# Row maxima of the last attention layer from the high parts only, four heads at a time, at the head of each step

## The edit

The maxima of the other three blocks are made as those of the first: a group is one tile of 128 queries against one chunk of 512 keys for four heads, four products of 32 partitions each, in the four row tiles of TensorE, from the high parts. VectorE takes the maxima of two heads in one instruction over two banks. There are 24 groups; group 0 goes between the last projections, group s + 1 at the head of step s. A step on TensorE becomes: group, value products of two steps before, row of maxima for the next block, denominators, scores; before it was scores and maxima by turns, value products of one step before, denominators. The banks outside the value and denominator sums form three pairs: a group takes two of the pairs, the scores of a step two heads in each of two pairs. The row for the next block is turned and copied at the last step of a block (`ROWS_AT` 7, was 5).

```diff
-RING3 = 3
...
-STEP_MAX = SINGLES // NT
-LEAD = 4
-MAX_FIRST = 4
-PV_BANK, DEN_BANK, MAX_BANK = 3, 4, 5
-MAX_BANKS = 3
+BLOCK_GROUPS = NCH * TCH
+MAX_GROUPS = (BLK - 1) * BLOCK_GROUPS
+PV_BANK, DEN_BANK, PROJ_BANK = 2, 3, 6
+BANK_PAIRS = ((0, 1), (4, 5), (6, 7))
...
-ROWS_AT = 5
+ROWS_AT = NT - 1
...
-        UNIT_BANKS = (0, 1, 0, 1, 0, 1, 0, 1, 0, 1, 7, 4)
+        UNIT_BANKS = (0, 1, 0, 1, 0, 1, 0, 1, 0, 4, 5, 3)
...
+        def max_pair(group, of):
+            return BANK_PAIRS[(group - 1 + of) % len(BANK_PAIRS)]
+
+        def ring_bank(kind, of, hd):
+            if kind == "rows":
+                return PROJ_BANK if of == BLK - 1 else ring_bank("score", NT * of - 1, 0)
+            if of + 1 >= MAX_GROUPS:
+                return (0, 1, 4, 5)[hd]
+            return (*BANK_PAIRS[(of + 2) % len(BANK_PAIRS)], *BANK_PAIRS[of % len(BANK_PAIRS)])[hd]
...
-            def row_max3(c):
...
-                if c >= MAX_BANKS:
-                    pe.wait_ge(max3_done, c - MAX_BANKS + 1)
-                mm(max_bank(c), stacks[g][0][0:ST, ch, hd, tile(t)], stacks[g][1][0:ST, half, hd, :], start=True, stop=True).then_inc(max3_made, 1)
+            def group_maxima(group):
+                n, t, half = 1 + group // BLOCK_GROUPS, group % BLOCK_GROUPS // NCH, group % NCH
+                g, ch = n // NCH, n % NCH
+                if group == 0:
...
+                else:
+                    pe.wait_ge(max3_done, 2 * group)
+                    if group == 1:
+                        pe.wait_ge(unit_full, qk_before(len(UNITS) - 1))
+                    else:
+                        pe.wait_ge(ring3_free, ring("score", group - 2, 1)[0] + 1)
...
+                for hd in range(HG):
+                    rows = slice(D * hd, D * (hd + 1))
+                    ins = mm(banks[:, max_pair(group, hd // 2)[hd % 2], :], qk3[g][0][0][rows, tile(ch * TCH + t)], qk3[g][1][0][rows, chunk(half)],
+                             start=True, stop=True)
+                    if hd % 2:
+                        ins.then_inc(max3_made, 1)
...
+                if hd == 2 and s + 1 < MAX_GROUPS:
+                    pe.wait_ge(max3_done, 2 * (s + 1) + 1)
                 mm(dst, stacks[g][1][0:ST + 1, jt // TCH, hd, tile(jt % TCH)], stacks[g][0][0:ST + 1, ch, hd, :], start=True, stop=True).then_inc(ring3_full, 1)
...
+            convolve3(len(UNITS) - LATE)
+            group_maxima(0)
+            for n in range(len(UNITS) - LATE + 1, len(UNITS)):
                 convolve3(n)
-            for c in range(maxima_before(0)):
-                row_max3(c)
             for s in range(STEPS3):
                 n, jt = s // NT, s % NT
-                maxima = list(maxima_by(s))
+                if s + 1 < MAX_GROUPS:
+                    group_maxima(s + 1)
+                if s >= 2:
+                    weigh3(s - 2)
+                if jt == ROWS_AT and n + 1 < BLK:
+                    turn_max3(n + 1)
+                for g in sums_at(s - 1):
+                    denominators(g)
                 for hd in range(HG):
                     score3(s, hd)
-                    for c in maxima[hd:hd + 1]:
-                        row_max3(c)
-                for c in maxima[HG:]:
-                    row_max3(c)
-                if s:
-                    weigh3(s - 1)
-                for g in sums_at(s):
-                    denominators(g)
-                if jt == ROWS_AT and n + 1 < BLK:
-                    turn_max3(n + 1)
+            weigh3(STEPS3 - 2)
...
-            def row_max3(c):
...
-                nc.vector.tensor_reduce(half_max[:, n % 2, m // NCH, m % NCH:m % NCH + 1], max_bank(c), AX_X, ALU.max).then_inc(max3_done, 1)
+            def group_maxima(group):
...
+                for of in range(2):
+                    dve.wait_ge(max3_made, 2 * group + of + 1)
+                    first = max_pair(group, of)[0]
+                    nc.vector.tensor_reduce(of_heads[:, 2 * of:2 * of + 2, t], banks[:, first:first + 2, :], AX_X, ALU.max).then_inc(max3_done, 1)
```

More of the change, by code:

```diff
@@ L49 @@
 STEPS3 = BLK * NT
-RING3 = 3
 PB3 = 5
 PAIRS = HG * TCH
-SINGLES = NCH * PAIRS
-STEP_MAX = SINGLES // NT
-LEAD = 4
-MAX_FIRST = 4
-PV_BANK, DEN_BANK, MAX_BANK = 3, 4, 5
-MAX_BANKS = 3
+BLOCK_GROUPS = NCH * TCH
+MAX_GROUPS = (BLK - 1) * BLOCK_GROUPS
+PV_BANK, DEN_BANK, PROJ_BANK = 2, 3, 6
+BANK_PAIRS = ((0, 1), (4, 5), (6, 7))
 SUM_AT = 4
@@ L298, in build @@
         for _s in range(STEPS3):
-            if _s % NT == ROWS_AT + 1 and _s // NT + 1 < BLK:
+            if _s % NT == ROWS_AT and _s // NT + 1 < BLK:
                 RING.append(("rows", _s // NT + 1, 0))
             RING += [("score", _s, hd) for hd in range(HG)]
+        def max_pair(group, of):
[6 more added lines that the diff above has]
+            return (*BANK_PAIRS[(of + 2) % len(BANK_PAIRS)], *BANK_PAIRS[of % len(BANK_PAIRS)])[hd]
+        RING_BANK = [ring_bank(*use) for use in RING]
         def ring(*use):
@@ L309, in ring_before @@
             return max((n + 1 for n in range(use) if RING_BANK[n] == RING_BANK[use]), default=0)
[L311 to L328, removed]
         def row_bank(n):
@@ L334, in proj_bank @@
         def proj_bank(t):
-            return banks[:, MAX_BANK + 1 + t, :]
+            return banks[:, PROJ_BANK + t, :]
         def rows_turned(n):
@@ L723, in first_maxima @@
                         ins.then_inc(first_made, 1)
-            def row_max3(c):
-                n, m = 1 + c // SINGLES, c % SINGLES
-                hd, t, half = m // (NCH * TCH), m // NCH % TCH, m % NCH
+            def group_maxima(group):
+                n, t, half = 1 + group // BLOCK_GROUPS, group % BLOCK_GROUPS // NCH, group % NCH
                 g, ch = n // NCH, n % NCH
[L730 to L738, removed]
-                    pe.wait_ge(first_done, 2 * NCH * TCH)
-                if max_bank_number(c) == UNIT_BANKS[len(UNITS) - 2] and c < MAX_BANKS:
-                    pe.wait_ge(unit_full, qk_before(len(UNITS) - 1))
-                if c >= MAX_BANKS:
-                    pe.wait_ge(max3_done, c - MAX_BANKS + 1)
-                mm(max_bank(c), stacks[g][0][0:ST, ch, hd, tile(t)], stacks[g][1][0:ST, half, hd, :], start=True, stop=True).then_inc(max3_made, 1)
+                if group == 0:
+                    pe.wait_ge(first_done, 2 * NCH * TCH)
+                    pe.wait_ge(unit_hi, len(UNITS) - LATE)
+                    pe.wait_ge(unit_full, qk_before(len(UNITS) - LATE))
+                else:
[4 more added lines that the diff above has]
+                        pe.wait_ge(ring3_free, ring("score", group - 2, 1)[0] + 1)
+                if group == BLOCK_GROUPS:
+                    pe.wait_ge(unit_hi, len(UNITS))
+                for hd in range(HG):
[4 more added lines that the diff above has]
+                        ins.then_inc(max3_made, 1)
             def turn_max3(n):
@@ L756, in score3 @@
                 if jt == 0 and hd == 0:
[L757 to L762, removed]
+                    if STACKS[POOL_STACK] == ("q", g, (ch,)):
+                        pe.wait_ge(pool_stacked, 3 * POOL_HEADS * DMA)
+                    pe.wait_ge(*stack_of("q", g, ch))
+                    for key_chunk in range(NCH):
+                        pe.wait_ge(*stack_of("k", g, key_chunk))
                     pe.wait_ge(ones_placed, g + 1)
@@ L768, in score3 @@
                     pe.wait_ge(ring3_free, before)
-                if use == four_from:
-                    pe.wait_ge(max3_done, (BLK - 1) * SINGLES)
+                if hd == 2 and s + 1 < MAX_GROUPS:
+                    pe.wait_ge(max3_done, 2 * (s + 1) + 1)
                 mm(dst, stacks[g][1][0:ST + 1, jt // TCH, hd, tile(jt % TCH)], stacks[g][0][0:ST + 1, ch, hd, :], start=True, stop=True).then_inc(ring3_full, 1)
@@ L816, in project @@
                 elif t == 0:
-                    pe.wait_ge(max3_done, (BLK - 1) * SINGLES)
+                    pe.wait_ge(max3_done, 2 * MAX_GROUPS)
+                    pe.wait_ge(*rows_copied(BLK - 1))
                 for group in groups:
@@ L846, in _ @@
             turn_max3(0)
-            for n in range(len(UNITS) - LATE, len(UNITS)):
+            convolve3(len(UNITS) - LATE)
+            group_maxima(0)
+            for n in range(len(UNITS) - LATE + 1, len(UNITS)):
                 convolve3(n)
-            for c in range(maxima_before(0)):
-                row_max3(c)
             for s in range(STEPS3):
                 n, jt = s // NT, s % NT
-                maxima = list(maxima_by(s))
+                if s + 1 < MAX_GROUPS:
[6 more added lines that the diff above has]
+                    denominators(g)
                 for hd in range(HG):
                     score3(s, hd)
-                    for c in maxima[hd:hd + 1]:
-                        row_max3(c)
-                for c in maxima[HG:]:
-                    row_max3(c)
-                if s:
-                    weigh3(s - 1)
-                for g in sums_at(s):
-                    denominators(g)
```

(26 more changed lines are left out.)

## What the kernel has to compute

```python
NUM_HEADS, HEAD_DIM, SCALE = 8, 32, 32 ** (-0.5)
tokens = x.reshape(B, C, N).transpose(0, 2, 1)                 # N = 1024, C = 256
qkv = (tokens @ w_proj + b_proj).reshape(B, N, NUM_HEADS, 3 * HEAD_DIM)
q, k, v = jnp.split(qkv, 3, axis=-1)
attn = jnp.einsum('bihd,bjhd->bijh', q, k) * SCALE
attn = softmax(attn, axis=2)
res = jnp.einsum('bijh,bjhd->bihd', attn, v).reshape(B, N, NUM_HEADS * HEAD_DIM)
out = res @ w_out + b_out + tokens
```

## Where the time went without the edit

| | |
|---|---|
| time, median of 3 runs (lowest to highest) | 347.99 us (347.73 to 348.31) |
| the profiled execution: its own time, its span | 348.75 us, 346.9 us |
| cores of that execution, shortest to longest | 344.4 to 346.9 us |
| busy TensorE matmul (PE) | 332.9 us, 96% |
| busy TensorE weight load (PEld) | 232.9 us, 67% |
| busy VectorE (DVE) | 237.7 us, 69% |
| busy ScalarE (ACT) | 169.9 us, 49% |
| busy GpSimd (POOL) | 140.7 us, 41% |
| chain that ended last, by engine | PE 77%, DVE 13%, ACT 4%, DMA 3% |

### One profiled run, no edit

How to read it: one execution, slowest core, us unless ns; L and a number is a source line. 1 busy time by engine, 2 the same in 40 slices (tenths; PEclk the granted TensorE clock), 3 DMA queues, 4 the chain that set the end, 5 groups by cost and what they waited for, 6 DMA issues and landing times.

```text
span 346.9 us, 4866 instructions; the slowest of 8 cores (344.4 to 346.9 us)
## 1 busy us (share of the span) xinstructions
PE 332.9 (96%) x1886; PEld 232.9 (67%) x1886; DVE 237.7 (69%) x364; ACT 169.9 (49%) x313; POOL 140.7 (41%) x97
## 2 busy tenths in 40 slices
PE   8899999999999999999799999999999999999994
PEld 6678887889788778878599766744544454433342
DVE  0675789554956895535995289588777867738973
ACT  1253556320634563425784305475556467579830
POOL 0310556400005564000893434476656777660220
PEclk9999999999999999999999999999999999999999
DMA  6570000000000000000000034568200000000003
GB/s 132 153 271 0 3 0 2 1 0 2 0 2 0 0 2 2 0 2 0 0 2 3 0 83 105 132 153 197 62 1 2 0 1 2 0 4 0 0 32 91
DMA packets 7239, 12.49 MB, mean 36 GB/s; under 512 B 1616, under 2 KB 2832, under 8 KB 7216
## 3 DMA queue, kind: packets, MB, share of 16 engines
q1 hardware_dynamic: 6736, 11.64, 13.1%
q0 software_dynamic: 192, 0.39, 0.5%
q10 hardware_dynamic: 288, 0.15, 0.1%
HBM read 4.80 MB, written 1.05 MB: 17 GB/s over the span
## 4 chain that ended last, share of the span: by engine, by line
PE 77%; DVE 13%; ACT 4%; DMA 3%; issue 1%; POOL 0%; SPq 0%; DVEq 0%; ACTq 0%
PE banks L438 33%; PE banks L771 10%; PE banks L782 9%; PE banks L744 6%; PE banks L585 5%; PE banks L789 4%; DMA xa<-in_x 3%; DVE row_max L1276 2%; DVE full_max L1278 2%; DVE half_max L1380 2%; PE banks L705 2%; DVE turned L1284 2%; ACT probs L930 2%; PE banks L455 1%; PE banks L707 1%; DVE bias L1274 1%
## 5 line engine op out<-in xcount | busy, mean ns | idle before, releaser
L1380 DVE TENSOR_REDUCE half_max<-banks 128x1 f32<-128x512 f32 x96 | 59.4, 682 | 20.0 <-PE banks L744 20.0
L438 PE MATMUL banks<-turned,v_hi 128*128 128x512 f32 (+1 forms) x240 | 63.3, 353 | 0.0
L771 PE MATMUL banks<-turned 97*128 97x512 f32 x128 | 49.0, 424 | 0.3 <-ACT h L1035 0.3
L1095 POOL TENSOR_TENSOR probs<-probs,rden 128x1024 f32<-128x1024 f32 x24 | 45.5, 1894 | 1.9
L1093 POOL TENSOR_TENSOR rden<-den,neg_one 128x1 f32<-128x1 f32 x24 | 13.0, 540 | 80.7 <-ACT probs L930 80.7
L438 PEld LDWEIGHTS banks<-turned,v_hi 128*128 128x128 f32 x240 | 41.2, 189 | 5.8 <-issue 0.7
L771 PEld LDWEIGHTS banks<-turned 97*128 97x128 f32 x128 | 23.2, 188 | 28.6 <-issue 13.0
L438 PE MATMUL banks<-turned,v_lo 128*128 128x512 f32 (+1 forms) x120 | 41.7, 347 | 0.0
L930 ACT ACTIVATE probs<-banks,bias 128x1024 f32<-128x1024 f32 x24 | 26.8, 1117 | 29.2 <-DVE bias L1279 25.3
L744 PE MATMUL banks<-turned 96*128 96x512 f32 x96 | 39.8, 420 | 0.5 <-DVE half_max L1380 0.3
L1284 DVE TENSOR_TENSOR turned<-banks,turned 128x512 fp32r<-128x512 f32 x48 | 30.8, 684 | 12.4 <-ACT turned L936 12.4
(11 more groups left out here) (199 smaller groups left out, 636.8 us busy)
## 6 DMA issues: line engine op xcount, KB each, us to landing
turned<-u_lo SPq DMA_DIRECT2D x24, 64.0 KB, 2.0
turned<-v_lo SPq DMA_DIRECT2D x12, 128.0 KB, 2.4
turned<-v_hi SPq DMA_DIRECT2D x12, 128.0 KB, 2.4
turned<-u_hi SPq DMA_DIRECT2D x18, 64.0 KB, 2.0
xa<-in_x SPq DMA_DIRECT2D x2, 512.0 KB, 8.8
raw<-in_w SPq DMA_DIRECT2D x4, 256.0 KB, 8.0
raw<-in_w SPq DMA_DIRECT2D x2, 512.0 KB, 8.8
out<-xa SPq DMA_DIRECT2D x4, 256.0 KB, 3.1
```

The costliest lines, as they stand in the source:

```text
L438: ins = mm(dst, lhs[i], rhs[j], start=first and n == 0, stop=last and n == 2)
L771: mm(dst, stacks[g][1][0:ST + 1, jt // TCH, hd, tile(jt % TCH)], stacks[g][0][0:ST + 1, ch, hd, :], start=True, stop=True).then_inc(ring3_ ...
L1095: tt(probs[:, it % PB, :], probs[:, it % PB, :], rden[:, it:it + 1].to_broadcast([P, N]), ALU.mult).then_inc(p_done[l], 1)
L1380: nc.vector.tensor_reduce(half_max[:, n % 2, m // NCH, m % NCH:m % NCH + 1], max_bank(c), AX_X, ALU.max).then_inc(max3_done, 1)
```

## Forecast, written ahead of the run

TensorE's order of work was taken to bound the kernel; 71 us against 73.3 for twenty steps, plus about 0.7 us saved in steps 0 and 1, summed to -3.0 us: 345.0 us, range 341.8 to 347.8.

## Timing with the edit

Run time went up by 0.78%.

The kernel became slower: the median of five executions is 352.11 us against 348.29 us of the kernel before, and the ratio is 1.0078 with a 95% interval of 1.0040 to 1.0117. Two of the five, 381.08 and 387.55 us, fell in a slower state, with granted clocks of 0.81 to 0.91 on the cores of one die each time; they count in the median but not in the ratio, and the other three took 350.52 to 352.11 us. The kernel before took 347.73 to 348.83 us. The profiled execution has a span of 350.2 us on its slowest core, core 6, which is also the slowest core in the profile before (346.9 us).

A forecast was written before the change was run, and what follows sets the result against it.

The forecast's parts named there:

- twenty steps from 2 to 22: Main stretch of steps: 20 x 3.15 us plus 9 x 0.9 us for denominators, 71 us against 73.3 before.
- Steps 0 and 1: First two steps, which have no value products: claimed to save about 0.7 us more.
- The mechanism: In each step, a closed loop: group, value products, score, two exponentials, hand-over; so not all saved work becomes time.
- Its period: One round of the closed loop in a step without denominators: about 3.15 us, a little above VectorE's loop.
- with denominators: In nine of the twenty steps, denominators lie inside the loop and add some 0.9 us net of overlap.
- Taking 96 full products off TensorE: On TensorE's queue: 96 full products go, 24 groups of four row tiles at about 0.5 us come in.
- VectorE's work: Maxima on VectorE: claimed unchanged, 1.22 us for two heads together, about 2.4 us a group.
- Behind step 22: Steps after 22, where scores already have four banks: no change expected.
- The way to the other side: Head of each step: TensorE stands 0.25 us longer, twenty steps cost 5 us more, about 350 us; slower had 0.15.

## Review

### Why the prediction was wrong

The prediction was 345.0 us, a gain of 3.0 us, and the kernel took 352.11 us against 348.29. Two steps of it failed: its sum took TensorE at full clock throughout, and its twenty steps from 2 to 22 gain nothing even at full clock. The main cause of the slower time is the granted clock of TensorE, which the prediction did not have as a term at all: on the slowest core it fell to 0.50 (1.2 of 2.4 GHz) in the second of the 32 steps and stayed there into the fifth. When eight idle-filling products were put into the first two steps, and nothing else was changed, the clock stayed at 1.00 on all cores of the profiled execution, and the time went from 1.0078 (1.0040 to 1.0117) to 1.0017 (0.9994 to 1.0040) of the kernel before. In the traces the 32 steps went from 107.4 us on the slowest core to 103.0; the kernel before needs 102.9. So the clock explains the loss, some 4 us; the gain of 3 us that is missing too is a matter of the steps themselves.

Point by point:

- **Steps 0 and 1 were forecast to gain 0.7 us, because no value products stand in them yet.** At full clock they do gain, 0.4 us: from the exponentials of step 0 to those of step 2 it took 6.73 us with the eight products put in, against 7.13 before. But what I counted as a gain is what brought the loss. The old kernel kept TensorE filled there with 96-row maxima, nine products a step with the scores. The new one has four scores and a short group, and on the slowest core it waited 1.73 us in 4.8 for VectorE and ScalarE before the clock fell; the same steps took 8.19 us. The clock fell in this stretch on all eight cores. It came back at different times, which is why the same steps 2 to 5 took 13.5 us on one core and 10.6 us on another.
- **The twenty steps from 2 to 22 were to take 71 us instead of 73.3.** This step of the sum failed too. With the clock up they take 73.5 to 73.6 us, 0.2 more than before, so the forecast gain here is gone whole. The mechanism is the forecast one, a loop in which each waits for the one ahead: group, value products, score, two exponentials, next group. Its period was mis-sized at 3.15 us and measures 3.28, with denominators 4.05 against 4.14. The trace of the changed kernel says where: 0.61 us from the start of the score to its exponential, not the 0.53 us that I read at step 2 of the kernel before, and 0.14 us from the second exponential to the next group instead of 0.1; the steps that turn the row of maxima take another 0.15 to 0.2 us. An error of 0.13 us is small for one step, but the forecast gain was only 0.12 us a step.
- **Taking 96 full products off TensorE does not shorten the steps, because the new order makes TensorE wait for what it has just given away**, the scores to ScalarE and the group to VectorE. Per step it now stands idle about 0.65 us ahead of the group. With the value products moved out of that loop, between the second and third score, and the eight products put in, two steps came from 7.42 to 6.86 us with no idle time left; this shows the loop. There TensorE's own queue sets the step. The whole kernel gained nothing by it (351.29 us): the steps behind step 22 took 25.4 us instead of 22.7, and on three cores the clock fell around a block's end, where exponentials came late.
- **VectorE's work was to stay as it was**, and it did: 56.6 us of maxima after 59.4, 1.22 us for two heads.
- **Behind step 22 no change was expected**: 22.7 us after 22.5.
- **The way to the other side was a wait 0.25 us longer in each step, for about 350 us.** The time came near it by luck, since most of the cause was another. The longer wait is real, but about half that size, and costs what the forecast gain was; the loss on top is the clock.

### What to carry to other kernels

Work that is taken off a matrix engine which sets the pace may be what keeps its clock up: ask for each stretch, the first steps of a loop above all, what the engine does while the pipeline fills, and look at the granted clock per core before you explain a difference. A change that turns a queue of ready work into a loop through other engines has to be summed with the hand-overs of the steady steps, read in the steps that carry all waits, since an error of a tenth of a microsecond counts once per step. And when an edit makes such a loop shorter, check what waits at its rare steps, as at the end of a block here, before judging it by the total.

### What the runs showed of the hardware

Ahead of the fall in the changed kernel's first steps TensorE on the slowest core had stood idle in three stretches of 0.40 to 0.67 us, 1.73 us in 4.8; on core 1 it was two, 0.64 and 0.40 us. The steady steps of the same kernel, 0.65 us idle in 3.28 us, kept the full clock on every core. The Trainium skill, "TensorE: Matmul & The Clock Gate", section "A second HAM failure mode: psum-queue depth-cycling", tells of a kernel in which short pauses between groups of matmuls, from going round the PSUM banks, were frequent enough to make the clock swing between its levels; this case agrees for the first two steps, where the clock fell behind pauses of 0.40 to 0.67 us, and not for the steady ones, whose pauses of 0.65 us left it at 1.00.

The clock also fell behind one longer idle stretch. In the run with the value products between the second and third score, and with the eight idle-filling products in the first two steps, TensorE's timeline on core 5 and the windows there read:

```profile
258.28 0.73 PE L764 MATMUL banks<-turned 97*128 97x512 f32 x2
260.14 0.51 PE L735 MATMUL banks<-v_lo,v_hi 32*128 32x512 f32 x4 [1.12 <-ACT probs3b L1038]
260.57 0.95 PE L764 MATMUL banks<-turned 97*128 97x512 f32 x2
261.46 1.30 PE L775 MATMUL banks<-probs3a,raw 128*32 128x512 f32 x8
...
264.57 1.94 PE L782 MATMUL banks<-probs,ones 128*32 128x512 f32 x8
```

```profile
255.00:260.00 5.00, 4.01 (x26) 1.10 (x24) 2.36 (x2) 3.19 (x7) 4.34 (x1) 1.00 0.00 0
260.00:265.00 5.00, 4.86 (x24) 1.74 (x28) 2.68 (x3) 3.14 (x6) 2.08 (x1) 0.72 0.01 3
```

After 1.12 us without work the denominators take 1.94 us instead of 1.06. Cores 0 to 3 ran the same program in the same execution with the clock at 1.00 there, behind the same 1.12 us (core 0 at 260.54 us); core 4 held it behind that stretch and lost it behind the next one of 1.12 us, at 289.71 us. So such a stretch brings the clock down in some cases and not in others, and why is not settled by these runs.

The four row tiles gave less than four times. A group of four is followed by the next product 0.44 us after its start, where full products of 512 columns follow one another at 0.23 us (226.08, 226.31 and 226.54 us in the projections on core 6), four in 0.92 us: 2.1 times. The Trainium skill, "TensorE: Matmul & The Clock Gate", section "Measured speedup vs the span model", gives 3.07 times for four row tiles of 32 rows and 512 columns. The measurement here is lower; each group stands alone between products of other shapes, but no run shows that this is the reason.
